# A fused perceiver layer on one core: the first queries emptied through masks, the order of the first step's products and turned tiles changed

## The chip, the cores and the metric

One core of one Trainium2 chip. The metric is device microseconds (us) of one execution of the program on that core; the times given are medians over several executions.

## What is computed

```
x  : (64, 32, 256)      ctx : (64, 257, 256)      16 heads of 16 channels
x = x + CrossAttention(LayerNorm(x), ctx)   # q, k, v projections, scores * 0.25,
                                            # sparsemax over 257 keys, then Wo
x = x + SelfAttention(LayerNorm(x))         # 32 queries, causal, softmax
x = x + TopOneExpert(LayerNorm(x))          # 8 experts, gate of the likeliest one

def sparsemax(x):                           # per row of 257 scores
    zs   = -sort(-(x - max(x)));  cssv = cumsum(zs) - 1
    k    = max(sum(zs > cssv / rho), 1);  tau = cssv[k - 1] / k
    return clip(x - tau, 0)
```

## The kernel before, in words

The 64 batches are 16 groups (`g`) of 4 (`b`); a group's 4 x 32 query rows fill the 128 partitions, and `x_sb` holds x as 16 tiles of 128x256. The threshold of sparsemax is found by Newton steps on VectorE (DVE) over rows of 257 scores, the maxima of eight first.

The program has two parts. `queries` is the first block. It loads x and the weights, takes the layer norm's statistics of all 16 tiles, normalises the first four (groups 0 to 3), turns them on TensorE (PE), and projects them to queries, 512 columns at a time in two halves `m` of the output channels. ScalarE (ACT) empties them with scale and bias to `q_t` (L174) and SP writes `q_t` out to DRAM (`queries`, L97). A block ends when all engines have reached its end, and the next begins then.

`fused_layer` is the second block and holds the rest. It is software-pipelined in steps `k` from -1 to 15, then a tail. Step `k` makes the scores of group `k+1`, the Newton steps of group `k`, weights, outputs, self-attention and experts of groups `k-1` to `k-5`. Every engine has its own order, written out by hand (`step` in each engine's function), and semaphores tie them.

What stands around the change:

- Scores of batch `b` (`scores`, L677) are PE products of 32x64 blocks of `q_bd` with the keys `k_t`. `q_bd` holds a group's queries spread in such a way that of two heads in a block of 32 channels each has its own 32 columns and zeros elsewhere (`j`, the parity of the 16-channel slice). It has two buffers, `g % 2`, zeroed in the first block. `load_queries(g)` fills one by 8 DMAs of 16 partitions each from the DRAM copy, L415; for group 0 four of them are issued by ACT (`spread_first_queries`, L1075), and `bd_in` counts them.
- `key(g, b, m)` makes the keys (L638), ACT copies them to `k_t` (L1068). `values` (L654) makes the values in one bank (`e_ps`, named `expert_ps`), which ACT empties (L1099) before the next batch's.
- `last_values` makes products of the 257th context row: one into `o_ps` (L684), which DVE spreads to `vl_wide` (`widened`), and, in the bank `e_ps`, a row of biases and turned last values (L687 to L691), which DVE spreads to `vl_heads` and copies to `row` (L1727, L1729, `lt_spread`). `row` is added to all of x once (L1706).
- The 12 later tiles (groups 4 to 15) are normalised by DVE (L1717) and turned by PE in pairs, `turn_tiles(i)` for i = 0 to 5 (L705), into `o_ps` and `e_ps` in turn; ACT copies them (`keep_tiles`, L1081) to a borrowed buffer. They become the later queries in steps 0 and 1 (`later_queries`), the first of which overwrite `q_t`.
- GpSimd (POOL) zeroes `al_wide` and `bd2` at the start of the second block (L572, L573).

In step -1, PE's order for one `b` is scores (0,b), turned tiles `b+2`, keys of the next batch; values (0,0) to (0,3) stand at its end, ahead of scores (1,0) of step 0. DVE takes the maxima (L1406) of group 0's batches 0 and 1, then adds `row` to x, then takes those of batches 2 and 3, then begins step 0 with sums (L1452) against the first guess.

## Time and profile before

| | us |
|---|---|
| median of 3 runs | 799.17 |
| lowest, highest | 792.12, 801.62 |
| the profiled execution | 794.88 |
| its span, first to last instruction | 793.1 |
| PE busy / DVE busy / ACT busy | 717.5 / 684.0 / 595.8 |
| mean granted clock of PE | 0.98 |

The profile is of one execution. PE, PEld, DVE, ACT, POOL and SP are the engines (PEld loads weights beside PE), a q behind the name is the engine's issuing of DMAs. In brackets behind a row stands the idle time before it and what ended it. "x8" is the number of instructions put together in one row. A matmul in fp32 shows as several rows of PE work, so counts in the trace are twice those in the program. The granted clock is a share of full speed, 1.00 being 2.4 GHz and 0.50 being 1.2 GHz. The chain of waits is followed back from the last instruction: at each step to what released it, or to the instruction before it on its engine.

### The profile page before, as it was taken

What the parts mean: (1) busy time and instruction counts of PE and PEld (TensorE: products, weight loads), DVE (VectorE), ACT (ScalarE), POOL (GpSimd) and SP (SyncE); (2) the same over time, 40 slices, a digit from 0 to 9 for tenths busy, and PEclk for the clock granted to TensorE, in tenths of its full rate; (3) what the DMA queues carried; (4) which work ended last, traced back from release to release, by engine and by line L of the source; (5) the groups of instructions that cost most, each with busy time, mean ns of one, the idle gap of its engine ahead of it and who ended that gap; (6) DMA issues with size and microseconds to landing.
All of it is one profiled execution on the core that took longest, in us unless ns stands there. A gap on an engine that the chain in (4) does not pass through costs nothing.

```text
span 793.1 us, 22075 instructions
## 1 busy us (share of the span) xinstructions
PE 717.5 (90%) x7295; PEld 513.6 (65%) x7295; DVE 684.0 (86%) x3011; ACT 595.8 (75%) x2010; POOL 101.7 (13%) x365
## 2 busy tenths in 40 slices
PE   4889987888999999999999999999999967988896
PEld 2566555666767777777777676777777754756552
DVE  5699999989799999999999999999999999533553
ACT  2445999889888788888879888888788867876320
POOL 1100001101102111102011111101111102110110
PEclk9999999999999999999999999999999989999998
DMA  7212152121110302030303021211200000000000
GB/s 275 51 60 69 56 173 94 51 65 19 39 44 9 79 12 76 13 78 11 79 10 78 13 73 17 57 34 15 74 11 17 13 15 15 12 13 3 8 7 17
DMA packets 73898, 36.76 MB, mean 46 GB/s; under 512 B 67305, under 2 KB 69746, under 8 KB 71602
## 3 DMA queue, kind: packets, MB, share of 16 engines
q1 hardware_dynamic: 71760, 34.03, 16.2%
q8 instruction: 61, 1.00, 0.5%
q10 hardware_dynamic: 2018, 1.25, 0.5%
q14 instruction: 59, 0.48, 0.2%
HBM read 25.55 MB, written 4.46 MB: 38 GB/s over the span
## 4 chain that ended last, share of the span: by engine, by line
PE 58%; DVE 25%; ACT 7%; issue 3%; SPq 2%; POOL 0%; DMA 0%; DVEq 0%; ACTq 0%
DVE junk_v L1452 12%; PE expert_ps L911 9%; PE quad_ps L638 8%; PE quad_ps L654 7%; PE quad_ps L749 5%; PE z_ps L803 3%; PE z_ps L824 3%; PE o_ps L764 3%; PE quad_ps L911 2%; PE quad_ps L677 2%; DVE top L1406 2%; ACT s_sb L1158 2%; PE z_ps L852 2%; PE z_ps L785 2%; PE z_ps L810 1%
## 5 line engine op out<-in xcount | busy, mean ns | idle before, releaser
L1452 DVE SCALAR_TENSOR_TENSOR junk_v<-s_sb,tau 128x257 bf16<-128x257 f32 x512 | 221.6, 481 | 1.1
L1158 ACT ACTIVATE s_sb<-s_sb,neg 128x257 f32<-128x257 f32 x256 | 133.6, 537 | 4.2 <-POOL neg L527 4.1
L1150 ACT ACTIVATE junk_a<-s_sb,neg 128x257 bf16<-128x257 f32 x256 | 128.6, 507 | 0.0
L638 PE MATMUL quad_ps<-ctx_sb,wk 128*128 128x257 f32 x448 | 109.7, 388 | 1.3 <-ACT s_sb L1107 1.3
L1452 DVE SCALAR_TENSOR_TENSOR junk_v<-s_sb,low 128x257 bf16<-128x257 f32 x256 | 109.7, 483 | 0.6
L1406 DVE MAX8 top<-s_sb 128x8 f32<-128x257 f32 x256 | 96.3, 413 | 2.4 <-ACT s_sb L1107 2.2
L911 PE MATMUL expert_ps<-f_w_exp,f_xt 128*128 128x512 f32 x192 | 96.8, 627 | 0.3 <-ACT f_xt L1221 0.3
L638 PEld LDWEIGHTS quad_ps<-ctx_sb,wk 128*128 128x128 f32 x448 | 83.1, 195 | 13.9 <-ACT s_sb L1107 3.2
L654 PE MATMUL quad_ps<-wv,ctx_sb 128*128 128x256 f32 x352 | 87.7, 392 | 1.3 <-ACT a_t L1115 1.3
L1115 ACT ACTIVATE a_t<-quad_ps 128x512 f32<-128x512 f32 x128 | 69.7, 605 | 17.4 <-PE quad_ps L749 17.3
L1107 ACT ACTIVATE s_sb<-quad_ps 128x516 f32<-128x516 f32 x128 | 70.1, 608 | 14.8 <-PE quad_ps L677 14.2
L749 PE MATMUL quad_ps<-ident,s_sb 128*128 128x128 f32 x512 | 67.6, 275 | 10.3 <-ACT s_sb L1158 5.2
L749 PEld LDWEIGHTS quad_ps<-ident,s_sb 128*128 128x128 f32 x512 | 57.7, 141 | 23.6 <-issue 13.3
L654 PEld LDWEIGHTS quad_ps<-wv,ctx_sb 128*128 128x128 f32 x352 | 63.2, 189 | 12.3 <-issue 1.6
L1158 ACT ACTIVATION_READ_ACCUMULATOR s_sb<-s_sb,neg 128x1 f32 x256 | 58.1, 227 | 0.0
L911 PEld LDWEIGHTS expert_ps<-f_w_exp,f_xt 128*128 128x128 f32 x192 | 33.1, 192 | 37.3 <-issue 31.6
L1150 ACT ACTIVATION_READ_ACCUMULATOR junk_a<-s_sb,neg 128x1 f32 x256 | 50.3, 197 | 0.0
L1068 ACT ACTIVATE k_t<-quad_ps 128x257 f32<-128x257 f32 x112 | 42.8, 394 | 7.8 <-PE quad_ps L638 7.6
L677 PE MATMUL quad_ps<-k_t,q_bd 32*64 32x258 f32 x1024 | 44.3, 401 | 4.7 <-issue 2.0
L545 POOL TENSOR_TENSOR f_var<-f_mv,f_eps 128x1 f32<-128x1 f32 x32 | 6.2, 194 | 311.5 <-DVE f_mv L1544 180.6
L764 PEld LDWEIGHTS o_ps<-a_t,v_sb 128*32 128x32 f32 x2048 | 32.3, 111 | 19.9 <-issue 18.1
L764 PE MATMUL o_ps<-a_t,v_sb 128*32 128x64 f32 x2048 | 42.7, 225 | 2.5 <-ACT o_sb L1132 2.4
(200 smaller groups left out, 1305.8 us busy)
## 6 DMA issues: line engine op xcount, KB each, us to landing
ctx_sb<-in_ctx_t SPq DMA_DIRECT2D x16, 1028.0 KB, 5.2
x_sb<-in_x SPq DMA_DIRECT2D x4, 512.0 KB, 5.7
f_w_exp<-in_w_exp SPq DMA_DIRECT2D x1, 2048.0 KB, 9.6
al_wide<-al_t SPq DMA_DIRECT2D x128, 1.0 KB
out_x<-f_acc SPq DMA_DIRECT2D x16, 128.0 KB, 3.4
q_bd<-queries SPq DMA_DIRECT2D x124, 16.0 KB, 1.9
f_bd<-f_q SPq DMA_DIRECT2D x112, 16.0 KB, 1.9
o_t<-o_sb SPq DMA_DIRECT2D x104, 16.0 KB
```

Source lines behind the costliest of these rows:

```text
L638: mm = nc.tensor.matmul(key_bank(g, m)[:, 0:LK], wk[:, c, m * P:(m + 1) * P], ctx_sb[:, g % 2, b, c, :], start=(c == 0), stop=(c == NC - 1))
L654: mm = nc.tensor.matmul(value_bank(g)[:, j * D:(j + 1) * D], ctx_sb[:, g % 2, b, c, j * P:(j + 1) * P], wv[:, c, :], start=(c == 0), stop= ...
L677: mm = nc.tensor.matmul(a_ps[64 * c:64 * c + 64, t, 0:W], q_bd[h, g % 2, c * G + b, :], k_t[h, b % 2, c, :], start=True, stop=True)
L749: mm = nc.tensor.transpose(a_ps[:, j, t * P:(t + 1) * P], s_sb[:, g % 3, b, t, j * P:(j + 1) * P], ident[:, :])
L764: mm = nc.tensor.matmul(o_ps[32 * t:32 * t + 32, c * 2 * LQ:(c + 1) * 2 * LQ], v_sb[:, g % 3, b, j, at:at + 32], a_t[:, b % 2, j, t * P + ...
L911: mm = nc.tensor.matmul(expert_ps[expert_bank(g, p)], xt2[:, g % 2, c, :], w_exp[:, c, p * 512:(p + 1) * 512], start=(c == 0), stop=(c == ...
L1107: nc.scalar.activation(s_sb[:, g % 3, b, 2 * pair:2 * pair + 2, :], a_ps[:, 2 * pair:2 * pair + 2, 0:W], ACT.Copy, bias=SHIFT).then_inc(s_ ...
L1115: nc.scalar.activation(a_t[:, b % 2, j, :], a_ps[:, j, :], ACT.Copy).then_inc(turn_kept, 1)
L1150: nc.scalar.activation(junk_a[:, r % JUNK, :], s_sb[:, g % 3, r // T, r % T, 0:LK], ACT.Relu, bias=neg4[:, g % 2, r:r + 1], accum_out=f4[: ...
L1158: ins = nc.scalar.activation(row, row, ACT.Relu, bias=neg5[:, g % 2, r:r + 1], accum_out=weight_sum[:, g % 2, r:r + 1])
L1406: ins = v.max(top[:, r, :], s_sb[:, g % 3, r // T, r % T, 0:LK])
L1452: newton.post(v.scalar_tensor_tensor(junk_v[:, r % JUNK, :], row, t[:, 0, r:r + 1], row, ALU.is_gt, ALU.mult, accum_out=total[:, 0, r:r + 1]))
```

## The change

It has four parts.

1. In `queries`, ACT empties each half `m` of the first group's queries (the first 128 columns) twice more, straight from the bank into `q_bd[:, 0]`, once per parity `j`, with scale and bias multiplied by a 0/1 mask of the 16-channel slices (`half_scale`, `half_bias`, made by DVE from `quad_mask`). The 8 DMAs for group 0 are gone, four from SP and four from ACT, with PE's wait for them.
2. The second group's queries are spread from `q_t` on chip; no wait for the DRAM copy stands before them. ACT waits for that copy before it overwrites `q_t`.
3. The two memsets of GpSimd move to the first block; there the square root for tiles 4 to 15 moves between ACT's two halves.
4. In `fused_layer`, PE makes only the first product of `last_values` before scores (0,0); the rest (`last_products`) stands behind key (0,1), and DVE spreads them (`spread_last_products`) behind the maxima of batch 0. Tiles are turned in `o_ps` alone: pairs 0 and 1 behind scores (0,2) and (0,3), pairs 2 to 5 behind values (0,0) to (0,3). DVE normalises all 12 tiles first.

PE at the start of the fused block, from key (0,0) (`z_ps<-ctx_sb,wk`) to the third scores (`quad_ps<-k_t,q_bd`), before:

```order
L638 MATMUL z_ps<-ctx_sb,wk 128x257 x4
L684 MATMUL o_ps<-wv,last 64x256 x2
L687 MATMUL expert_ps<-wo,bv_b 128x256 x2
L688 MATMUL expert_ps<-bo,ones 128x256
L691 MATMUL expert_ps<-last,wv 128x64 x4
L705 MATMUL o_ps<-ident,s_sb 128x128 x4
L705 MATMUL expert_ps<-ident,s_sb 128x128 x4
L677 MATMUL quad_ps<-k_t,q_bd 64x258 x8
L705 MATMUL o_ps<-ident,s_sb 128x128 x4
L638 MATMUL z_ps<-ctx_sb,wk 128x257 x4
L677 MATMUL quad_ps<-k_t,q_bd 64x258 x8
```

and of the change, the same place:

```order
L642 MATMUL z_ps<-ctx_sb,wk 128x257 x4
L688 MATMUL o_ps<-wv,last 64x256 x2
L681 MATMUL quad_ps<-k_t,q_bd 64x258 x8
L642 MATMUL z_ps<-ctx_sb,wk 128x257 x4
L693 MATMUL expert_ps<-wo,bv_b 128x256 x2
L694 MATMUL expert_ps<-bo,ones 128x256
L697 MATMUL expert_ps<-last,wv 128x64 x4
L681 MATMUL quad_ps<-k_t,q_bd 64x258 x8
L642 MATMUL z_ps<-ctx_sb,wk 128x257 x4
L681 MATMUL quad_ps<-k_t,q_bd 64x258 x8
L711 MATMUL o_ps<-ident,s_sb 128x128 x4
```

The first scores stand ahead of the products and of both turnings, the second scores behind the products, and the first turning behind the third scores.

PE where the values of group 0 stand (`expert_ps<-wv,ctx_sb`), before:

```order
L677 MATMUL quad_ps<-k_t,q_bd 64x258 x8
L705 MATMUL expert_ps<-ident,s_sb 128x128 x4
L638 MATMUL z_ps<-ctx_sb,wk 128x257 x4
L654 MATMUL expert_ps<-wv,ctx_sb 128x256 x16
L677 MATMUL quad_ps<-k_t,q_bd 64x258 x8
```

and of the change:

```order
L658 MATMUL expert_ps<-wv,ctx_sb 128x256 x4
L711 MATMUL o_ps<-ident,s_sb 128x128 x4
L658 MATMUL expert_ps<-wv,ctx_sb 128x256 x4
L711 MATMUL o_ps<-ident,s_sb 128x128 x4
L658 MATMUL expert_ps<-wv,ctx_sb 128x256 x4
L711 MATMUL o_ps<-ident,s_sb 128x128 x4
L658 MATMUL expert_ps<-wv,ctx_sb 128x256 x4
L711 MATMUL o_ps<-ident,s_sb 128x128 x4
L681 MATMUL quad_ps<-k_t,q_bd 64x258 x8
```

Four batches of values stood in a row; a pair of turned tiles now stands behind each, the last ahead of scores (1,0).

DVE from the start of the fused block to step 0, before:

```order
L1717 TENSOR_SCALAR s_sb<-x_sb,ln_mv,ln_root 128x256 x4
L1723 COPY vl_wide<-o_ps 64x64 x4
L1727 TENSOR_TENSOR vl_heads<-expert_ps,head_mask 128x512 x2
L1729 COPY row<-expert_ps 128x256
L1717 TENSOR_SCALAR s_sb<-x_sb,ln_mv,ln_root 128x256 x8
L1406 MAX top<-s_sb 128x8 x8
L1706 TENSOR_TENSOR x_sb<-x_sb,row 128x4096
L1406 MAX top<-s_sb 128x8 x8
L1419 TENSOR_REDUCE top_sum<-top 128x16
```

and of the change:

```order
L1726 TENSOR_SCALAR s_sb<-x_sb,ln_mv,ln_root 128x256 x12
L1732 COPY vl_wide<-o_ps 64x64 x4
L1406 MAX top<-s_sb 128x8 x4
L1719 TENSOR_TENSOR vl_heads<-expert_ps,head_mask 128x512 x2
L1721 COPY row<-expert_ps 128x256
L1406 MAX top<-s_sb 128x8 x4
L1708 TENSOR_TENSOR x_sb<-x_sb,row 128x4096
L1406 MAX top<-s_sb 128x8 x8
L1419 TENSOR_REDUCE top_sum<-top 128x16
```

The spreads and `row` moved behind the first batch's maxima, the eight later tiles ahead of everything.

The diff, cut to its core:

```diff
@@ -75,6 +75,7 @@
 x_n = sb("ln_x", [P, G, D])
+half, half_scale, half_bias = sb("q_half", [P, 2]), sb("q_half_scale", [P, 2]), sb("q_half_bias", [P, NC, 2])
@@ -102,8 +103,10 @@
         nc.gpsimd.memset(ones[:, :], 1.0).then_inc(prepared, 1)
-        nc.gpsimd.memset(q_bd[:, :, :, :], 0.0).then_inc(prepared, 1)
-        pool.wait_ge(prepared, 3)
+        nc.gpsimd.memset(q_bd[:, 1], 0.0).then_inc(prepared, 1)
+        nc.gpsimd.memset(al_wide[:, :, :, :], 0.0).then_inc(prepared, 1)
+        nc.gpsimd.memset(bd2[:, :, :, :], 0.0).then_inc(prepared, 1)
+        pool.wait_ge(prepared, 5)
@@ -145,13 +148,19 @@
         statistics(range(G, 3 * G))
+        dve.wait_ge(c_in, 32)
+        v.tensor_tensor(half[:, :], quad_mask[:, 0:2], quad_mask[:, 2:4], ALU.add).then_inc(scaled, 1)
...
         v.tensor_scalar(bq_s[:, :], bq[:, :], SCALE, None, ALU.mult).then_inc(scaled, 1)
+        dve.wait_ge(scaled, 2)
+        v.tensor_scalar(half_scale[:, :], half[:, :], SCALE, None, ALU.mult)
+        for m in range(NC):
+            ins = v.tensor_scalar(half_bias[:, m, :], half[:, :], bq_s[:, m:m + 1], None, ALU.mult)
+        ins.then_inc(scaled, 1)
...
         roots(1, G, NG)
-        dve.wait_ge(c_in, 32)
@@ -168,13 +177,18 @@
                                  ACT.Copy).then_inc(kept, 1)
-        act.wait_ge(scaled, 1)
+        act.wait_ge(scaled, 3)
...
             act.wait_ge(q_made, m + 1)
+            for j in range(2):
+                nc.scalar.activation(q_bd[:, 0, m * G:(m + 1) * G, j * LQ:(j + 1) * LQ],
+                                     q_ps[:, m, 0:P].rearrange("p (b q) -> p b q", b=G), ACT.Identity,
+                                     bias=half_bias[:, m, j:j + 1], scale=half_scale[:, j:j + 1])
...
                                  bias=bq_s[:, m:m + 1], scale=SCALE).then_inc(q_kept, 1)
-        act.wait_ge(inv_made, 2)
-        nc.scalar.activation(root[:, G:NG], inv[:, G:NG], ACT.Sqrt).then_inc(root_made, 1)
+            if m == 0:
+                act.wait_ge(inv_made, 2)
+                nc.scalar.activation(root[:, G:NG], inv[:, G:NG], ACT.Sqrt).then_inc(root_made, 1)
@@ -408,11 +420,10 @@
                 sp.wait_ge(s_made, (g - 1) * G)
-            qv = q_dram[:, g:g + 1].rearrange("p o r q -> p (o r) q")
+            qv = q_t[:, 1].rearrange("p c (b q) -> p (c b) q", b=G) if g == 1 else q_dram[:, g:g + 1].rearrange("p o r q -> p (o r) q")
...
                 j = at // DH % 2
-                if g or at < P // 2:
-                    sp.dma_start(q_bd[at:at + DH, g % 2, :, j * LQ:(j + 1) * LQ], qv[at:at + DH]).then_inc(bd_in[g % 2], 16)
+                sp.dma_start(q_bd[at:at + DH, g % 2, :, j * LQ:(j + 1) * LQ], qv[at:at + DH]).then_inc(bd_in[g % 2], 16)
@@ -459,9 +466,8 @@
+        load_queries(1)
         sp.wait_ge(q_out, 16)
-        load_queries(0)
-        load_queries(1)
@@ -569,8 +575,6 @@
             pool.sem_clear(semaphore)
-        nc.gpsimd.memset(al_wide[:, :, :, :], 0.0).then_inc(al_zeroed, 1)
-        nc.gpsimd.memset(bd2[:, :, :, :], 0.0).then_inc(bd2_zeroed, 1)
@@ -645,7 +649,7 @@
                 else:
-                    pe.wait_ge(tiles_kept, (NG - G) // 2)
+                    pe.wait_ge(lt_spread, 1)
@@ -667,8 +671,8 @@
                 pe.wait_ge(value_kept, n)
-            if b == 0:
-                pe.wait_ge(bd_in[g % 2], (g // 2 + 1) * (16 * P // DH))
+            if b == 0 and g:
+                pe.wait_ge(bd_in[g % 2], (g + 1) // 2 * (16 * P // DH))
@@ -683,6 +687,8 @@
             mm.then_inc(lv_made, 1)
+
+        def last_products():
@@ -695,14 +701,14 @@
             pe.wait_ge(normed, 2 * i + 2)
-            if i < 2:
-                pe.wait_ge((widened, lt_spread)[i], 1)
+            if i:
+                pe.wait_ge(tiles_kept, i)
             else:
-                pe.wait_ge(tiles_kept, i - 1)
+                pe.wait_ge(widened, 1)
...
                     at = (2 * i + j) * D + c * P
-                    mm = nc.tensor.transpose((o_ps, e_ps)[i % 2][:, c * D + j * P:c * D + (j + 1) * P], x_n[:, at:at + P], ident[:, :])
+                    mm = nc.tensor.transpose(o_ps[:, c * D + j * P:c * D + (j + 1) * P], x_n[:, at:at + P], ident[:, :])
@@ -917,8 +923,8 @@
                     scores(nxt, b)
-                if k == -1:
-                    turn_tiles(b + 2)
+                if k == -1 and b >= 2:
+                    turn_tiles(b - 2)
@@ -944,6 +950,8 @@
                     key(after_group, after, 1)
+                if k == -1 and b == 0:
+                    last_products()
@@ -969,12 +977,11 @@
                     values(nxt, b)
+                    turn_tiles(b + 2)
...
         last_values()
-        turn_tiles(0)
-        turn_tiles(1)
@@ -1068,17 +1075,10 @@
-        def spread_first_queries():
-            act.wait_ge(q_out, 16)
-            for at in range(P // 2, P, DH):
-                j = at // DH % 2
-                act.dma_start(q_bd[at:at + DH, 0, :, j * LQ:(j + 1) * LQ],
-                              q_dram[at:at + DH, 0:1].rearrange("p o r q -> p (o r) q")).then_inc(bd_in[0], 16)
-
...
             act.wait_ge(tiles_made, i + 1)
-            nc.scalar.activation(x_nt[i // 2][:, :, i % 2 * D:(i % 2 + 1) * D], (o_ps, e_ps)[i % 2][:, :].rearrange("p (c n) -> p c n", c=NC),
+            nc.scalar.activation(x_nt[i // 2][:, :, i % 2 * D:(i % 2 + 1) * D], o_ps[:, :].rearrange("p (c n) -> p c n", c=NC),
@@ -1087,6 +1087,8 @@
             act.wait_ge(q_made, i + 1)
+            if i == 0:
+                act.wait_ge(q_out, 16)
@@ -1240,8 +1242,8 @@
                     keep_scores(nxt, b, 1)
-                if k == -1:
-                    keep_tiles(b + 2)
+                if k == -1 and b >= 2:
+                    keep_tiles(b - 2)
@@ -1291,12 +1293,10 @@
                     keep_values(nxt, b)
+                    keep_tiles(b + 2)
...
         keep_key(0, 0, 1)
-        spread_first_queries()
-        keep_tiles(0)
-        keep_tiles(1)
@@ -1684,6 +1684,8 @@
                 j3=lambda: largest(nxt, (3,)), j5=lambda: add_bias_of_projection(first)))
+            if nxt == 0:
+                spread_last_products()
@@ -1711,23 +1713,24 @@
+        def spread_last_products():
+            dve.wait_ge(lt_made, 1)
+            for c in range(NC):
+                v.tensor_tensor(vl_heads[:, c], e_ps[:, D + c * B:D + (c + 1) * B].unsqueeze(2).to_broadcast([P, B, P // DH]),
+                                head_mask[:, :].unsqueeze(1).to_broadcast([P, B, P // DH]), ALU.mult)
+            v.tensor_copy(row[:, :], e_ps[:, 0:D]).then_inc(lt_spread, 1)
+
...
-        normalise_tiles(range(G, 2 * G))
+        normalise_tiles(range(G, NG))
...
         ins.then_inc(widened, 1)
-        dve.wait_ge(lt_made, 1)
-        for c in range(NC):
-            v.tensor_tensor(vl_heads[:, c], e_ps[:, D + c * B:D + (c + 1) * B].unsqueeze(2).to_broadcast([P, B, P // DH]),
-                            head_mask[:, :].unsqueeze(1).to_broadcast([P, B, P // DH]), ALU.mult)
-        v.tensor_copy(row[:, :], e_ps[:, 0:D]).then_inc(lt_spread, 1)
-        normalise_tiles(range(2 * G, NG))
```

Left out are the declarations (`al_wide`, `bd2` and the masks' buffers move to the first part) and the waits for the two memsets.

## Rows read from the trace of the kernel before

**Rows 1.** The page, the chain that ended last: shares of the span by engine.
```profile
...
PE 58%; DVE 25%; ACT 7%; issue 3%; SPq 2%; POOL 0%; DMA 0%; DVEq 0%; ACTq 0%
...
```

**Rows 2.** The chain of waits, 0 to 60 us: start us, us, what.
```profile
...
30.28 0.62 PE quad_ps L677 x16
...
31.48 1.75 PE z_ps L638 x8
...
33.79 0.69 PE quad_ps L677 x16
...
40.96 0.69 PE quad_ps L677 x16
...
43.99 1.74 PE expert_ps L654 x8
...
45.75 0.61 ACT v_sb L1099
...
53.76 0.62 PE quad_ps L677 x16
...
```

**Rows 3.** The timeline, all engines, 0 to 60 us: start us, us, engine, line, operation.
```profile
...
20.51 3.53 PE L638 MATMUL z_ps<-ctx_sb,wk 128*128 128x257 f32 x8 [2.38 <-PEq L88]
...
21.57 0.96 POOL L572 MEMSET al_wide<- 128x1024 f32 x1 [18.87 <-remote]
...
23.97 1.16 PE L684 MATMUL o_ps<-wv,last 128*64 128x256 f32 x4
...
24.47 1.41 ACTq L1075 DMA_DIRECT2D q_bd<-queries  x3
...
25.06 1.13 PE L687 MATMUL expert_ps<-wo,bv_b 128*128 128x256 f32 x4
...
27.89 1.29 DVE L1727 TENSOR_TENSOR vl_heads<-expert_ps,head_mask 128x512 f32<-128x512 f32 x2 [2.11 <-PE expert_ps L691]
...
29.65 0.63 PE L705 MATMUL expert_ps<-ident,s_sb 128*128 128x128 f32 x4 [1.36 <-DVE row L1729]
...
```

**Rows 4.** Windows of 1 us: PE, PEld, DVE, ACT, POOL busy, granted clock, DMA.
```profile
...
21.00:22.00 1.00, 1.00 (x4) 0.81 (x3) 1.00 (x3) 0.00 (x0) 0.42 (x1) 0.50 0.04 8
...
24.00:25.00 1.00, 1.00 (x5) 0.51 (x4) 0.00 (x0) 0.48 (x2) 0.00 (x0) 0.91 0.24 37
...
```

**Rows 5.** The timeline of DVE, 30 to 46 us.
```profile
...
35.82 1.41 DVE L1406 MAX8 top<-s_sb 128x8 f32<-128x257 f32 x4 [2.19 <-ACT s_sb L1107]
37.15 4.40 DVE L1706 TENSOR_TENSOR x_sb<-x_sb,row 128x4096 f32<-128x4096 f32 x1
41.47 2.93 DVE L1406 MAX8 top<-s_sb 128x8 f32<-128x257 f32 x8
44.44 0.29 DVE L1419 TENSOR_REDUCE top_sum<-top 128x16 f32<-128x128 f32 x1
...
```

**Rows 6.** The timeline, all engines, the end of the query block.
```profile
...
18.17 0.69 ACT L174 ACTIVATE q_t<-q_ps,bq_s 128x512 f32<-128x512 f32 x1 [2.01 <-PE q_ps L191]
...
18.88 0.33 SPq L97 DMA_DIRECT2D queries<-q_t  x1
...
19.70 0.28 DVE L155 TENSOR_REDUCE head_mask<-ident 128x8 f32<-128x128 f32 x1
...
```

**Rows 7.** Line L1717, 15 to 40 us: ns min/median/max, first and last start.
```profile
...
L1717 DVE TENSOR_SCALAR s_sb<-x_sb,ln_mv,ln_root x12: 402/406/2230, 20.5 to 31.7; 128x256 f32<-128x256 f32 x12
...
```

**Rows 8.** The page, DMA issues: KB each, median us to landing.
```profile
...
q_bd<-queries SPq DMA_DIRECT2D x124, 16.0 KB, 1.9
...
```

**Rows 9.** The timeline of DVE, 58 to 66 us.
```profile
...
61.44 0.25 DVE L1466 RECIPROCAL inv<-tau 128x16 f32<-128x16 f32 x1
...
```

**Rows 10.** The chain of waits again, 53 to 80 us and 140 to 232 us.
```profile
...
60.49 1.10 ACT s_sb L1107 x2
...
156.84 1.74 PE quad_ps L638 x8
...
160.46 0.61 ACT f_q L1173 x2
...
```

More of the change, by code:

```diff
@@ L58, in queries @@
 def queries(nc, a, x_sb, ident, quad_mask, wk, wv, wo, bk, early, q_bd, q_dram, ctx_sb, ctx_in, q_out):
-    wq, bq_s, bv_b, bo, ones, last, vl_wide, vl_heads, head_mask, mv, root, q_t = early.values()
+    wq, bq_s, bv_b, bo, ones, last, vl_wide, vl_heads, head_mask, mv, root, q_t, al_wide, bd2 = early.values()
     with ExitStack() as ctx:
@@ L217, in build @@
                 ("vl_wide", [B, T, D]), ("vl_heads", [P, NC, B, P // DH]), ("head_mask", [P, P // DH]), ("ln_mv", [P, NG, 2]),
-                ("ln_root", [P, NG]), ("q_t", [P, G, NC, P]))}
+                ("ln_root", [P, NG]), ("q_t", [P, G, NC, P]), ("al_wide", [P, 4, NC, P]), ("bd2", [P, NC, G, T * LQ]))}
             q_bd = sb("q_bd", [P, 2, NC * G, 2 * LQ])
@@ L309, in fused_layer @@
         al_t = sb("al_t", [G * T, P])
-        al_wide = sb("al_wide", [P, 4, NC, P])
         o_sb = sb("o_sb", [P, NC * G, 2 * LQ])
@@ L333, in fused_layer @@
         q2, k2, v2 = sb("f_q", [P, NC, P]), sb("f_k", [P, NC, P]), sb("f_v", [P, G, D])
-        bd2 = sb("f_bd", [P, NC, G, T * LQ])
         s2 = sb("f_s", [P, T * G, LQ])
@@ L346, in fused_layer @@
         ok, least, least_all = sb("ok", [P, ROWS]), sb("least", [P, 1]), sb("least_all", [1, 1])
-        wq, bq_s, bv_b, bo, ones, last_in, vl_wide, vl_heads, head_mask, ln_mv, ln_root, q_t = early.values()
+        wq, bq_s, bv_b, bo, ones, last_in, vl_wide, vl_heads, head_mask, ln_mv, ln_root, q_t, al_wide, bd2 = early.values()
         borrowed = w_exp[:, :, :].rearrange("p c n -> p (c n)")
@@ L385, in fused_layer @@
         top_made, d4_made, checked = sem("top_made"), sem("d4_made"), sem("checked")
-        pool_first, al_zeroed, bd2_zeroed = sem("pool_first"), sem("al_zeroed"), sem("bd2_zeroed")
+        pool_first = sem("pool_first")
         dve_waited, dve_newton, dve_guess = sem("dve_waited"), sem("dve_newton"), sem("dve_guess")
@@ L429, in spread_last @@
                     sp.wait_ge(act_bank_emptied, ACT_USES["last", g] + 1)
-                    if g == 0:
-                        sp.wait_ge(al_zeroed, 1)
                     first = g % 4 * (G * P // DH)
@@ L441, in spread_queries @@
                     sp.wait_ge(act_bank_emptied, ACT_USES["qk", g] + 1)
-                    if g == 0:
-                        sp.wait_ge(bd2_zeroed, 1)
                     for at in range(0, P, DH):
```

## The prediction, made before the changed kernel ran

> **What bounds the kernel now.** I read the chain of waits over the whole span first. It spends 58% on PE and 25% on DVE [rows 1], so one number for a bound hides an order in time. Read piece by piece from the start, it is PE's until the first scores of group 1 are kept. There, near 61.6, the chain passes to DVE, and by 156.84 it is back on PE [rows 10]. No piece of it starts at a fixed time: each is released by work before it. So what is saved before 61.6 should be saved at the end, if both engines that meet there come earlier.
>
> They do meet there. PE's side is the copy of scores (1,1), 60.49 + 1.10 = 61.59, and DVE's reciprocal, the last thing ahead of its first maximum of group 1, runs from 61.44 for 0.25 [rows 9, 10]. An edit that helps one of them alone gives about 0.2 us. I need the shift of both.
>
> Then the timeline of the start. PE stands still for 1.36 us until DVE has written `row`, turns the second pair of tiles at 29.65 [rows 3], and only then issues the first scores, at 30.28. From there one batch takes 3.5 to 3.6 us (33.79 to 40.96 holds two, 3.59 each): scores 0.62, a turning 0.59, keys 1.75, and the rest, some 0.6, a wait for ACT's copy of the keys. The values take 2.68 us a batch (45.73 to 53.76 holds three), of which about 0.65 is a wait for ACT's copy, 0.61 and the hand-over [rows 2]. DVE takes the maxima of batch 1 at 35.82, adds `row` to x at 37.15, and takes batches 2 and 3 from 41.47 to 44.44, where the first step's own work begins [rows 5]. The clock is the third thing: PE idles from about 18.1 to 20.51, runs at 0.50 of its clock (1.2 GHz) in 21 to 22, and at 0.91 in 24 to 25, on its way to full (2.4 GHz) [rows 4].
>
> **The query block.** ACT gains four copies of 128x128 into `q_bd`, two per half of the output channels. The nearest row is the later copy of queries, two in 0.61 us, 0.31 each [rows 10]. The first pair and the q_t copy behind it run while PE makes the second product, which arrives at 18.17 [rows 6]. The second pair does not hide: q_t would end at 18.17 + 0.61 + 0.69 = 19.47 instead of 18.86. In exchange the square root for the later 12 tiles moves ahead of the second pair, so DVE's five small operations behind it, today ending at 19.98, end near 18.1. SP's issue of the query store then ends last: 19.47 + 0.02 + 0.33 = 19.82 [rows 6]. Today PE starts 0.53 behind the last engine's end (20.51 - 19.98), so it would start at 20.35: **0.15 us earlier**. With ACT copies of 0.36 it would be 0.05. The four small new DVE operations on masks come ahead of the inputs of that root, but ACT takes it only behind its first three copies, so there is room. GpSimd's two memsets, one from 21.57 with 0.96 us [rows 3], move to the start, where DVE still waits for x.
>
> In the fused block today one normalisation took 2.23 us where the median of the twelve is 0.41 [rows 7]; the two memsets ran from 21.57, in the same stretch [rows 3]. That stall of 1.8 us goes, but it was hidden: behind the first four tiles DVE waits for the first last-value product, which PE ends near 25.1 [rows 3]. Now all twelve come first, and at 0.41 or less each they end by 25.3, ahead of the first maxima at 27. I count 0. The Trainium skill (SBUF — State Buffer, "Who interferes with whom") has it that a single-input fp32 operation of this kind and a GpSimd operation take an exclusive lock in turn; by that rule the row is this block, and the sum stays as it is.
>
> **The first scores.** PE's order is now key (0,0), the first last-value product, scores (0,0). The first two take 20.51 to 25.06 before, thus 20.36 to 24.91 [rows 3]. Keys end 1.1 us before that and are kept while the product runs, so scores (0,0) start at 24.91, where today they start at 30.28: **5.37 earlier**. What stood between, 5.22 us from 25.06, was the wait for `row` of 1.36, two turnings (0.63 and 0.59), and so 2.64 of products. The mask copies matter only because of this: today the queries of group 0 come by DMAs, the last of them whose issue ends at 25.88 [rows 3] with a median of 1.9 to landing [rows 8], thus 27.8; today that hides behind the stall.
>
> **Given back at once.** The products (2.64 us) will stand behind key (0,1): scores (0,1) at 24.91 + 0.62 + 1.75 + 2.64 = 29.92, today 33.79: **3.87 earlier**. Scores (0,2) follow a batch without turning (3.59 less 0.59): 32.92. The next batch has one: scores (0,3) at 36.51. From scores (0,3) to the first values is 3.03 (40.96 to 43.99), so values start at 39.54, **4.45 earlier** [rows 2].
>
> **Between the values.** Four turnings of 0.59 to 0.63 go where PE waits 0.65 for ACT's copy [rows 2, 3]. ACT has room: values copy 0.61, tile copy 0.60, period 2.68. Three turnings are hidden, the fourth stands before scores (1,0): 53.76 - 4.45 + 0.59 = 49.90, **3.86 earlier**. If each hidden one slips by 0.2, 0.6 of that goes.
>
> **DVE.** Its products are ready at 24.91 + 0.62 + 1.75 + 2.83 = 30.11 (2.83 from 25.06 to 27.89 today), and the spreads and `row` take at most 1.76 (27.89 until PE is released at 29.65), to 31.87. Maxima of batch 1 follow its scores by 2.03 us (33.79 to 35.82): 31.95, so `row` is just out of the way. Then 1.33 to the addition (33.28), 4.32 to the next maximum (37.60), 2.97 for the last two batches: first step at 40.57, today 44.44: **3.87 earlier** [rows 2, 5]. Scores of batch 3 are kept near 38.5 and their maxima begin at 39.1, so these don't gate.
>
> Both engines arrive 3.9 earlier at 61.6, and the sum is -3.9 us. SP's queue only gets shorter there (8 issues before the last values' store instead of 12). The wait of ACT for the query store before it overwrites `q_t` stands near 65 us and the store is issued at 19.8; were it ever late, key copies would stand behind it in ACT's queue and PE would wait for those.
>
> Span 793.1, time of that execution 794.88: less 3.9 it is 791.0. The median of the runs shown is 799.17 (792.12 to 801.62), 4.3 above that execution, so I forecast 799.17 - 3.9 = **795.3**. Bounds of the sum itself: 0.1 less for the block's start and 0.6 less for slipping turnings, 3.2; above, 1.78 more if the clock does not fall in key (0,0) (3.53 us there, 1.75 later [rows 2, 3]), 5.7.
>
> **Rivals.**
> - *The shift is given back later.* After 156.84 PE carries the chain, and a stretch where DVE, ACT or SP's issues meet could be late for a reason of its own. For it: the chain changes engine often between 157 and 232. Against it: no piece waits for a fixed time. Result 799.2.
> - *The clock, against us.* PE's order at the start is another, its waits fall elsewhere, and the reduced rate lasts beyond 25. Place: scores (0,0) to scores (1,0). PE's work there is 2.64 + 4 x 0.62 + 4 x 1.75 + 6 x 0.59 + 4 x 1.75 = 22.7 us at full clock, and it doubles: 799.2 + 22.7 - 3.9 = 818.0; if it lasts for the first half only, 11.3 - 3.9 = 7.4 more than today, 806.6. It decides from 3.9 us of such work done at 1.2 GHz. Against it: PE waits less between the first product and 31 us than it does today, and the clock comes back during the product behind key (0,0), work that stays as it is [rows 4].
> - *The clock, for us.* It does not fall in key (0,0), since the idle time before it is 0.15 shorter: 5.7 gained, 793.5.
> - *The masks do nothing.* If scores (0,0) were held by something that I have missed until 27.8 (the landing of today), scores (0,1) would start at 27.8 + 0.62 + 1.75 + 2.64 = 32.8 and the gain would be 1.0: 798.2. I see no such wait; I count this with the first rival.
>
> The Trainium skill (TensorE: Matmul & The Clock Gate, "What's actually happening") says that the reduced rate is the default and that activity releases it. By that rule the idle 2.3 us ahead of the block still costs the low stretch, and it speaks against hopes of the third rival. The trace agrees as far as it goes: 0.50 in 21 to 22, behind an idle stretch of 2.38 us [rows 3, 4].
>
> **Chances.** Forecast 0.68 (own range 792.5 to 798, given how far runs of one kernel lie apart, 9.5 us). Given back, 0.17. Clock against, 0.07. Clock for us, 0.08. A range for 8 in 10 takes in the spread of the runs on both sides: 788.5 to 800.8. Two per cent is 16 us, about what a measurement of this kernel can tell from no change; the whole stretch that the change touches is 34 us long. So faster by over 2% is 0.02 (runs, not the change), slower by over 2% 0.04 (the clock for most of the stretch), within 0.94.
>
> **What would show it.** In the profile of the changed kernel: PE's first key at about 20.4; scores (0,0) at 24.9 without a wait behind the first product; scores (0,1) at 29.9; first values at 39.5, the turned tiles in their gaps with periods still of 2.7; DVE's first step at 40.6; DVE's first maximum of group 1 at 57.7. The first PE piece that now stands at 156.84 should stand near 152.9, and the span be 789.2. Wrong would be: ACT's first-block copies at 0.5 each, granted clock under 0.9 after 25, a period of values above 2.9, or any of these right and the span still at 793.

## The result, and the profile after

The changed kernel's median is **792.48 us** (785.33 to 797.45, 12 runs), that of the kernel before on the same chip 797.34 us (792.12 to 801.62, 12 runs). The ratio is 0.9936, with a 95% interval of 0.9907 to 0.9966, so 5.1 us less (2.7 to 7.4), where 3.9 was forecast. A repeat (below) gave 0.9966 (0.9935 to 0.9996), 2.7 us less (0.3 to 5.2). The intervals overlap from 2.7 to 5.2. Ratios leave out slow executions, those over 1.5% above the fastest of the same kernel: one of the change here, and three of the kernel before in the repeat, one of them at 861.96.

The profiled execution of the changed kernel took 796.97 us, with a span of 795.2. That is more than the 793.1 of the profiled execution before, though the medians say the opposite. So the two traces have to be compared piece by piece. First the start, the timeline of after, all engines (start us, us, engine, line, operation):

```profile
...
15.47 0.81 ACT L184 ACTIVATE q_bd<-q_ps,q_half_bias,q_half_scale 128x128 f32<-128x128 f32 x2 [4.00 <-PE q_ps L205]
16.17 0.69 ACT L187 ACTIVATE q_t<-q_ps,bq_s 128x512 f32<-128x512 f32 x1
...
20.46 3.35 PE L642 MATMUL z_ps<-ctx_sb,wk 128*128 128x257 f32 x8 [2.27 <-PEq L89]
...
23.74 1.34 PE L688 MATMUL o_ps<-wv,last 128*64 128x256 f32 x4
...
25.01 0.69 PE L681 MATMUL quad_ps<-k_t,q_bd 32*64 32x258 f32 x16
...
30.08 0.69 PE L681 MATMUL quad_ps<-k_t,q_bd 32*64 32x258 f32 x16
30.19 1.29 DVE L1719 TENSOR_TENSOR vl_heads<-expert_ps,head_mask 128x512 f32<-128x512 f32 x2 [1.76 <-PE expert_ps L697]
30.70 1.60 PEld L642 LDWEIGHTS z_ps<-ctx_sb,wk 128*128 128x128 f32 x8 [0.39 <-issue]
30.71 2.00 PE L642 MATMUL z_ps<-ctx_sb,wk 128*128 128x257 f32 x8
...
32.12 1.41 DVE L1406 MAX8 top<-s_sb 128x8 f32<-128x257 f32 x4 [0.30 <-ACT s_sb L1109]
...
33.27 0.69 PE L681 MATMUL quad_ps<-k_t,q_bd 32*64 32x258 f32 x16 [0.56 <-ACT k_t L1075]
33.45 4.41 DVE L1708 TENSOR_TENSOR x_sb<-x_sb,row 128x4096 f32<-128x4096 f32 x1
...
33.90 0.66 PE L711 MATMUL o_ps<-ident,s_sb 128*128 128x128 f32 x4
...
34.29 1.61 PEld L642 LDWEIGHTS z_ps<-ctx_sb,wk 128*128 128x128 f32 x8
34.40 1.90 PE L642 MATMUL z_ps<-ctx_sb,wk 128*128 128x257 f32 x8
...
39.73 1.89 PE L658 MATMUL expert_ps<-wv,ctx_sb 128*128 128x256 f32 x8
...
40.51 0.29 DVE L1419 TENSOR_REDUCE top_sum<-top 128x16 f32<-128x128 f32 x1
...
42.30 1.99 PE L658 MATMUL expert_ps<-wv,ctx_sb 128*128 128x256 f32 x8 [0.25 <-ACT v_sb L1101]
...
50.02 0.69 PE L681 MATMUL quad_ps<-k_t,q_bd 32*64 32x258 f32 x16
...
50.92 1.10 PE L723 MATMUL o_ps<-wo,vl_heads 128*128 128x256 f32 x4 [0.21 <-ACT f_w_exp L1081]
...
```

The reader is to see four things. The wait for `row` of 1.36 us [rows 3] is gone, and scores (0,0) stand right behind the first product at 25.01, 5.2 us before their old place. Of the old wait for ACT's copy between values, some 0.65, 0.25 is left, with a turning in it, and the period is 2.57, then 2.68 (the last values stand at 47.66). DVE's step 0 begins at 40.51 for 44.44 [rows 5]. And a small wait is new: the products behind scores (1,0) wait 0.21 for the copy of the last pair of tiles.

The windows of the same stretch (PE, PEld, DVE, ACT, POOL busy, granted clock, DMA):

```profile
...
21.00:22.00 1.00, 1.00 (x4) 0.78 (x3) 1.00 (x4) 0.00 (x0) 0.21 (x4) 0.50 0.86 317
...
25.00:26.00 1.00, 1.00 (x19) 0.58 (x19) 0.61 (x4) 0.20 (x1) 0.00 (x0) 1.00 0.19 24
...
27.00:50.00 23.00, 21.12 (x145) 15.86 (x144) 20.57 (x68) 11.10 (x31) 0.00 (x0) 1.00 0.06 12
...
```

The clock is at 0.50 (1.2 GHz) in 21 to 22, as before [rows 4], and back at 1.00 (2.4 GHz) from 25 on.

The row of line L1726 in the same trace (ns min/median/max, first and last start) and, on the page, the queries' DMAs:

```profile
...
L1726 DVE TENSOR_SCALAR s_sb<-x_sb,ln_mv,ln_root x12: 409/410/415, 20.9 to 24.4; 128x256 f32<-128x256 f32 x12
...
```
```profile
...
q_bd<-queries SPq DMA_DIRECT2D x112, 16.0 KB, 1.9
...
```

The one normalisation of 2.23 us [rows 7] is gone, together with the memsets beside it. The queries' DMAs are 112 for 124 [rows 8]: the 4 that SP issued for group 0 are gone, and 8 of group 1 read `q_t` now.

Then the chain of waits of after, at the end of step 0's first half and where the chain is back on PE:

```profile
...
57.56 0.46 issue
58.02 0.43 DVE top L1406
...
153.37 1.74 PE quad_ps L642 x8
...
```

Before, DVE's reciprocal at 61.44 [rows 9] was followed by the first maximum of group 1 at 61.61, in the timeline of DVE:

```profile
...
61.61 0.38 DVE L1406 MAX8 top<-s_sb 128x8 f32<-128x257 f32 x1
...
```

Now the reciprocal is at 57.52 (3.92 earlier), and 0.46 us of "issue" stand before the maximum at 58.02 (3.59 earlier). The piece of 156.84 [rows 10] is at 153.37: 3.47 earlier.

The prediction has PE and DVE meet at this maximum. They do not. `largest` makes the first four maxima of a group wait for the scores of its batch 0, and those of scores (1,1) are asked for only four maxima later. The timeline of after has both copies, of scores (1,0) and then of scores (1,1):

```profile
...
50.82 1.09 ACT L1109 ACTIVATE s_sb<-quad_ps 128x516 f32<-128x516 f32 x2
...
57.08 1.09 ACT L1109 ACTIVATE s_sb<-quad_ps 128x516 f32<-128x516 f32 x2
...
```

The first ends at 51.91, 6.1 us before the maximum, and the second at 58.17, when the maximum at 58.02 has begun. That the second ended at 61.59 before, 0.02 ahead of the maximum [rows 10], was a coincidence, and the chain of waits took it for the releaser. DVE's own timeline shows no idle time put down to another engine from step 0 (44.44, now 40.51) to the point near 153 where the chain goes to PE. So the shift of step 0 on DVE is what is carried on, whatever PE gains beside it.

What sets step 0 is scores (0,1). It follows them by 10.43 us in nine of the twelve traces, those below included (30.08 to 40.51 here), and by 10.65 or 10.66 in the three with the turned tiles behind every batch's scores (the kernel before twice, masks alone), whose last eight maxima take 2.93 us for 2.71.

Then the long way. Start of DVE's first operation (`top_sum<-top`) in five of the 16 steps, us, from the timelines of DVE; "again" is a second profiled execution of the same kernel:

| | key (0,0) | step 0 | step 1 | step 4 | step 5 | step 15 | span | span less step 15 |
|---|---|---|---|---|---|---|---|---|
| before | 20.51 | 44.44 | 76.33 | 176.30 | 217.47 | 639.79 | 793.1 | 153.3 |
| before again | 20.21 | 44.19 | 76.08 | 176.70 | 218.41 | 640.83 | 799.6 | 158.8 |
| after | 20.46 | 40.51 | 72.79 | 172.81 | 212.33 | 634.70 | 795.2 | 160.5 |
| after again | 19.12 | 37.54 | 69.81 | 169.78 | 212.22 | 634.51 | 785.6 | 151.1 |

After is 3.93 ahead at step 0, 3.54 at step 1, 3.49 at step 4, then 5.14 at step 5 and 5.09 at step 15, and 2.1 behind at the end. One kernel run twice shows swings of the same size: 5.5 us in the tail for before, 9.4 for after, and 2.9 between steps 4 and 5 for after. The windows of 640 to 800 us say what these are (PE, PEld, DVE, ACT, POOL busy, granted clock, DMA); before, before again, after, after again:

```profile
...
640.00:800.00 160.00, 124.86 (x1259) 83.44 (x1257) 87.68 (x305) 82.88 (x276) 19.58 (x75) 0.93 0.05 10
...
```
```profile
...
640.00:800.00 160.00, 130.20 (x1264) 86.16 (x1262) 88.69 (x307) 83.22 (x278) 20.29 (x78) 0.91 0.05 11
...
```
```profile
...
640.00:800.00 160.00, 129.30 (x1211) 85.72 (x1211) 82.92 (x281) 79.64 (x266) 19.55 (x74) 0.89 0.04 9
...
```
```profile
...
640.00:800.00 160.00, 120.06 (x1211) 80.08 (x1211) 82.62 (x280) 79.44 (x265) 19.32 (x74) 0.95 0.04 9
...
```

The tail of 153.3, 158.8, 160.5 and 151.1 us goes with a clock of 0.93, 0.91, 0.89 and 0.95: the lower the clock, the longer the tail, in the order of the clock and not of the kernel. From 260 to 640 us, where the clock is 1.00 in all four, each of steps 6 to 13 takes 42.3 to 42.4 us. So the profiled span of after says nothing against the change; it fell on an execution with much low clock.

### The profile page after: what moved, and what is told of

Read it like the earlier page. It is cut to its first block, busy times and chain, and to the rows that moved or that the text cites. A ratio compares the mean times of both kernels' runs of the same rounds, so it can differ in the third digit from the quotient of the medians.

```text
span 795.2 us, 22074 instructions
## 1 busy us (share of the span) xinstructions
PE 723.0 (91%) x7295; PEld 517.2 (65%) x7295; DVE 683.1 (86%) x3015; ACT 597.1 (75%) x2014; POOL 101.9 (13%) x365
## 4 chain that ended last, share of the span: by engine, by line
PE 57%; DVE 27%; ACT 6%; issue 3%; SPq 3%; DMA 0%; POOL 0%; DVEq 0%; ACTq 0%
DVE junk_v L1452 13%; PE expert_ps L917 9%; PE quad_ps L642 7%; PE quad_ps L658 7%; PE quad_ps L755 5%; PE z_ps L809 4%; PE z_ps L830 4%; PE quad_ps L917 3%; PE o_ps L770 3%; DVE top L1406 2%; ACT s_sb L1160 2%; PE quad_ps L681 2%; PE z_ps L858 2%; PE z_ps L791 2%; PE z_ps L816 1%
## 5 line engine op out<-in xcount | busy, mean ns | idle before, releaser
L770 PE MATMUL o_ps<-a_t,v_sb 128*32 128x64 f32 x2048 | 42.3, 223 | 2.5 <-ACT o_sb L1134 2.4
```

The costliest lines, as they stand in the source:

```text
L770: mm = nc.tensor.matmul(o_ps[32 * t:32 * t + 32, c * 2 * LQ:(c + 1) * 2 * LQ], v_sb[:, g % 3, b, j, at:at + 32], a_t[:, b % 2, j, t * P + ...
```

## The experiments

The theory after the result: the change gives 3.9 us at step 0, about 0.4 is lost by the end of step 0, and the rest of the difference between two traces is the clock. The kernels below take the change apart, and test the 0.4 and the clock. All were compared with the kernel before on the same chip; those that ran once give one time, and executions of one kernel lie some 10 us apart, so they are read from the trace. "Behind the key" is the time from the start of key (0,0), which takes out that the block starts at 19.0 to 21.1 in different executions.

**Masks alone.** The queries are emptied through masks, but the fused block keeps its old order.

```diff
-                if k == -1 and b >= 2:
-                    turn_tiles(b - 2)
+                if k == -1:
+                    turn_tiles(b + 2)
...
+        turn_tiles(0)
+        turn_tiles(1)
```

> The change with the old order of the fused block (products and turned tiles ahead of the first scores, turned tiles behind each batch's scores). Theory (the masks pay only because the new order asks for the queries early; what held the first scores was the wait for row): scores (0,0) start within 0.2 us of the kernel before (30.1 to 30.3), DVE's step 0 at 44.2 to 44.5, step 2 at 108.7 to 109.0. Rival (the spreading by DMA held the first scores): scores (0,0) earlier by 1 us or more, and step 0 with it.

Measured: 803.55 us (span 801.7, mean clock 0.970). Scores (0,0) at 30.09, step 0 at 44.32, which is 23.93 behind the key, as before (23.93). The masks alone give nothing. The moved memsets, which this kernel has too, give nothing either: the first four normalisations take 1.38 us for 3.20, and step 0 stays.

**Order alone.** The queries come by DMA, as before, into the new order.

```diff
-            for j in range(2):
-                nc.scalar.activation(q_bd[:, 0, m * G:(m + 1) * G, j * LQ:(j + 1) * LQ],
...
+            if b == 0:
+                pe.wait_ge(bd_in[g % 2], (g // 2 + 1) * (16 * P // DH))
```

> The change with group 0's queries spread by 8 DMAs through DRAM as before, the new order kept. Theory: scores (0,0) wait for the last of those DMAs, issued by ACT behind its key copies, and start near 27.1 instead of 25.0; the block itself starts some 0.7 us earlier than in the changed kernel, since ACT has four copies less (key (0,0) at 19.7). DVE's step 0 at 42 to 43, so of the 3.9 us of the change about 1.8 are left. Rival (the masks do nothing): step 0 at 40.5 or, by the earlier start, 39.8.

Measured: 791.81 us (span 790.0). The timeline of PE in this kernel:

```profile
...
19.04 1.98 PE L640 MATMUL z_ps<-ctx_sb,wk 128*128 128x257 f32 x8 [1.56 <-PEq L89]
20.94 1.08 PE L686 MATMUL o_ps<-wv,last 128*64 128x256 f32 x4
24.63 0.69 PE L679 MATMUL quad_ps<-k_t,q_bd 32*64 32x258 f32 x16 [2.61 <-DMA q_bd<-queries]
25.26 3.22 PE L640 MATMUL z_ps<-ctx_sb,wk 128*128 128x257 f32 x8
28.27 1.54 PE L691 MATMUL expert_ps<-wo,bv_b 128*128 128x256 f32 x4
...
```

PE waits 2.61 us for the DMA, and the clock, full in key (0,0), falls in key (0,1) behind that wait: 3.22 where at full clock it takes 2.00, and 1.54 for 1.02 in the product behind it (both of the warm kernel below), so 1.74 us. Scores (0,0) come 5.59 behind the key, where 7.4 were expected. Step 0 is 22.79 behind the key; before it was 23.93, in the change 20.05. Key (0,0) ran at full clock here and not in those two, which is worth 1.63 (the warm kernel below) and is taken back by the 1.74. So the order alone gives some 1.1 of 3.9, the masks alone 0, and the rest only both together: each removes one of two waits that end one after the other.

**Turned tiles alone.** The kernel before, with only pairs 2 to 5 moved between the values.

```diff
-                if k == -1:
-                    turn_tiles(b + 2)
...
                     values(nxt, b)
+                    turn_tiles(b + 2)
```

> The kernel before with one part of the change: turned pairs 2 to 5 stand behind the four batches of values instead of behind the four batches' scores; queries, products and pairs 0 and 1 as before. Theory (without a turning a batch of scores follows the last by 3.19 us instead of 3.59, and the values hide the turnings in ACT's gap): values period 2.68 still; DVE waits for batch 1 only, then is busy with row, so step 0 comes 0.4 us earlier (23.5 us behind the first key instead of 23.93), PE's scores (1,0) 1.0 us earlier. Rival (the turnings lengthen the values): period above 2.8 and step 0 or scores (1,0) no earlier.

Measured: 800.88 us (span 799.0, clock 0.972). The timeline of PE, then that of DVE:

```profile
...
42.09 1.89 PE L654 MATMUL expert_ps<-wv,ctx_sb 128*128 128x256 f32 x8
43.81 0.60 PE L705 MATMUL o_ps<-ident,s_sb 128*128 128x128 f32 x4
44.66 1.99 PE L654 MATMUL expert_ps<-wv,ctx_sb 128*128 128x256 f32 x8 [0.25 <-ACT v_sb L1098]
...
52.38 0.69 PE L677 MATMUL quad_ps<-k_t,q_bd 32*64 32x258 f32 x16
...
```
```profile
...
36.59 4.41 DVE L1704 TENSOR_TENSOR x_sb<-x_sb,row 128x4096 f32<-128x4096 f32 x1
40.91 2.72 DVE L1404 MAX8 top<-s_sb 128x8 f32<-128x257 f32 x8
43.66 0.29 DVE L1417 TENSOR_REDUCE top_sum<-top 128x16 f32<-128x128 f32 x1
...
```

First values 1.73 earlier than before (42.09 for 43.82 in the same view), scores (1,0) 1.31 earlier (52.38 for 53.69), but step 0 only 0.78 earlier (43.66 for 44.44 [rows 5]): scores (0,1) come 0.56 earlier (33.23 for 33.79), DVE's addition of `row` with them, as long as it was, and the last eight maxima take 2.72 us for 2.93. Of each figure 0.14 is the earlier start of key (0,0), 20.37 for 20.51; without it step 0 gains 0.64 and scores (1,0) 1.17, where 0.4 and 1.0 were expected. Step 4 is 0.69 earlier, so what is carried is DVE's gain, and PE's further gain is worth nothing here, as DVE does not wait for scores (1,0).

**Where the 0.4 goes: PE's side?** The last products of group 1 move from behind scores (1,0) to behind scores (1,1), so that these come earlier.

```diff
+                if k == 0 and b == 1:
+                    project_last(1)
...
-                if k == 0 and b < 2:
+                if k == 0 and b == 1:
```

> The changed kernel with the second pair of last-value products (project_last(1)) behind scores (1,1) instead of ahead. In the changed kernel DVE is free at 57.6 and takes the first maximum of group 1 at 58.0, so PE's side came 0.4 us later than DVE's. Theory (the two sides meet there, PE's is now late): DVE's step 1 comes 0.3 to 0.45 us earlier than in the changed kernel (72.4 instead of 72.8), and the steps behind it too. Rival (the 0.4 us are lost elsewhere, on DVE itself): step 1 stays at 72.8.

Measured: 794.35 us. Step 0 (41.11 to 73.44) is 32.33 long, as in the change (32.28), and before it was 31.89. Scores (1,1) came 0.86 us nearer to the key (56.01 - 21.05 = 34.96, for 56.28 - 20.46 = 35.82), and nothing changed. An earlier PE does not help, as the first maximum does not wait for these scores. The loss is on DVE itself.

**Where the 0.4 goes: DVE's stream?** The change has 4 more DVE instructions ahead of the fused block. Here 24 more stand there, which write a scratch tile.

```diff
+        for n in range(24):
+            v.memset(pad[:, n:n + 1], 0.0)
         statistics(range(G))
```

> The changed kernel with 24 memsets of one column on DVE while it waits for x at the very start; nothing reads them. In every run with the new query block DVE stands 0.25 us behind the first reciprocal of the second Newton round in step 0, for nothing that the profile shows, and step 0 lasts 32.27 us instead of 31.89 in the kernel before, even with the old order and with PE's side earlier. Theory (the stall sits at a place in DVE's instruction stream, which the 4 new instructions moved by 4): with 24 more it is not before the first maximum any more, and step 0 lasts 31.9 us or has its gap at another instruction. Rival (it belongs to the maximum or to what it waits for): the gap stays where it is, step 0 at 32.27.

Measured: 788.52 us, step 0 is 31.89 long. The timeline of DVE, first of the change, then of this kernel:

```profile
...
57.52 0.25 DVE L1466 RECIPROCAL inv<-tau 128x16 f32<-128x16 f32 x1
58.02 0.43 DVE L1406 MAX8 top<-s_sb 128x8 f32<-128x257 f32 x1 [0.24 <-issue]
...
```
```profile
...
54.63 0.25 DVE L1469 RECIPROCAL inv<-tau 128x16 f32<-128x16 f32 x1
54.80 0.38 DVE L1409 MAX8 top<-s_sb 128x8 f32<-128x257 f32 x1
...
```

From reciprocal to maximum 0.50 us there, 0.17 here. Over all traces: the seven with exactly 4 more instructions (the change twice, masks alone, order alone, later last products, and the warm kernel below twice) have a step 0 of 32.26 to 32.33; the five with none more or 28 more (before twice, tiles alone, this one and the last below) have 31.89 to 31.91. The clock does not matter for it: the change has 32.28 with the clock low in key (0,0) and 32.27 with it full. So the stall goes with the number of DVE's instructions ahead. Why is not shown. The four came with new buffers for the masks and the 24 with a scratch tile, so other places in memory are a rival that no run separates from the place in the instruction stream; and that it is the fetching of instructions was not shown either: the profile says only "issue".

**The clock at the start.** Two more matmuls, into a bank that nobody reads, stand behind the last product of queries, so that PE idles less ahead of key (0,0).

```diff
+        for c in range(NC):
+            nc.tensor.matmul(turned_ps[:, c, :], wq[:, c, 0:P], x_nt[:, c, :], start=True, stop=True)
```

> The changed kernel with two more matmuls of 128x512 behind the query projection, into banks that nobody reads, so that PE idles about 0.6 us instead of 2.3 us at the border of the two blocks. Theory (the low clock in key (0,0) follows that idle time): the granted clock stays 1.00 from 18 to 30, key (0,0) takes 1.75 to 1.95 us instead of 3.35, DVE's step 0 comes near 39.0 instead of 40.5 and the execution is 1.5 us shorter than the changed kernel's. Rival (the clock falls for another reason, or the extra work only delays the border): key (0,0) still 3.3 to 3.5 us, step 0 at 40.5 or later.

Measured: 789.83 us (786.44 to 791.52, 12 runs) against 794.07 before, ratio 0.9944 (0.9923 to 0.9966). The timeline of PE in this kernel, then in the second execution of the change:

```profile
...
17.37 1.88 PE L208 MATMUL ln_ps<-x_nt,wq 128*128 128x512 f32 x4
19.80 1.98 PE L644 MATMUL z_ps<-ctx_sb,wk 128*128 128x257 f32 x8 [0.55 <-PEq L89]
...
```
```profile
...
19.12 1.97 PE L642 MATMUL z_ps<-ctx_sb,wk 128*128 128x257 f32 x8 [2.26 <-PEq L89]
...
```

With PE busy until 0.55 us before, key (0,0) runs at full clock, and step 0 stands 18.42 behind the key instead of 20.05. The added work does not delay the border: from the end of the queries' product (17.53) to key (0,0) it is 2.27 us, as without it. But the unwarmed change ran at full clock too in its second execution, behind the same idle time (2.26 for 2.27). The last five rows of the queries' product show what was different, first in the change, then in its second execution:

```profile
...
14.31 3.89 PE L205 MATMUL q_ps<-x_nt,wq 128*128 128x512 f32 x5
...
```
```profile
...
14.43 2.43 PE L205 MATMUL q_ps<-x_nt,wq 128*128 128x512 f32 x5
...
```

In the first, rows stand 0.85 us apart to the end, in the second 0.43 from 14.98 on: the two levels of the clock, though the granted clock of that stretch is given as 1.00 in both. Of the five traces with 2.26 or 2.27 us of idle time, the clock held in the two whose product had reached the full level early (2.43 us, and 2.69 in the 24 instructions) and fell in the three where it came late (3.89, 3.67 in masks alone, 4.84 for six rows in later last products). In the warm kernel's second execution it also came late (3.47), and behind 0.55 us of idle time it held. So in that trace the two matmuls did what they were put there for. Why it comes early in one execution and late in another is not shown.

**The change and the warm kernel side by side, and the kernel before once more,** without an edit, on one chip.

> The changed kernel once more, beside the next one on the same chip. Theory (the change gives 3.5 us, and the rest of a difference between two profiled executions is where TensorE's clock falls): DVE's step 1 again within 0.3 us of 72.8 relative to a first key at 20.5, steps 6 to 15 again 42.33 us each, while step 4 to 5 and the tail behind step 15 (160.5 us in the first profile, 153.3 in the kernel before) may come out by several us otherwise. Rival (the longer tail belongs to the changed order): the tail is 160 us again.

> The kernel with two more matmuls at the border of the blocks once more, beside the changed kernel on one chip. Theory: key (0,0) at full clock again (1.98 us), step 0 again 1.6 us nearer to the first key, and the median 1.6 us (0.5 to 2.7) below the changed kernel's. Rival (what is won at the start is lost in low stretches of the clock behind it, as step 4 to 5 in its first profile suggests): the two medians within 0.5 us.

> The kernel before once more. Theory: step 0 at 44.4 for a first key at 20.5 and 31.89 us long again, steps 6 to 15 at 42.33 us each; the low stretches of the clock between 160 and 225 us and in the tail fall elsewhere, and with them alone the span moves. Rival (the clock's low stretches belong to the kernel's order and repeat): steps 3 to 5 and the tail as in the first profile within 0.3 us.

Measured: the change 792.12 us (787.46 to 796.42, 12 runs), ratio 0.9966 (0.9935 to 0.9996); the warm kernel 790.57 us (787.71 to 794.58, 12 runs), ratio 0.9947 (0.9914 to 0.9981); before 794.57 us in the median, its profiled execution 801.42. The traces of the change and of the kernel before are in the table above. Steps and tails came out as expected, except that steps 0 and 1 of the change stood 1.6 us nearer to its key, for the clock. The warm kernel's median is 1.55 us below the change's, with intervals that overlap: of the size of the 1.63 that it gains at step 0, but not shown by the times.

**Warm and shifted together.** Both edits, the two matmuls and the 24 instructions.

> The changed kernel with both additions: two more matmuls at the border of the blocks and 24 memsets on DVE while it waits for x. Theory (the parts add up): step 0 18.4 us behind the first key, 31.9 us long, clock 1.00 in key (0,0); median 5.2 us below the kernel before (ratio 0.993 to 0.994), of which 3.5 are the change's, 1.2 to 1.6 the clock's in the first key, 0.4 the stall's. Rival (the stall moves to another place that costs as much, or the start's gain is lost behind it): no better than 0.9955.

Measured: 789.29 us (785.1 to 791.86, 7 runs) against 794.64 before, ratio **0.9938** (0.9923 to 0.9954). Windows of 20 to 25 us, of the change and of this kernel:

```profile
...
20.00:25.00 5.00, 4.54 (x12) 2.78 (x12) 3.97 (x12) 0.95 (x4) 0.21 (x4) 0.66 0.40 123
...
```
```profile
...
20.00:25.00 5.00, 5.00 (x36) 3.38 (x35) 4.59 (x17) 2.44 (x9) 0.21 (x4) 1.00 0.32 80
...
```

The clock is 1.00 for 0.66, step 0 is 18.42 behind the key and 31.91 long: both edits do in the trace what they do apart, 2.0 us together. In time, its interval lies within that of the change (0.9907 to 0.9966), so no version is shown to beat it.

## Why the prediction was right, and where it was not

The forecast was 795.3, the median is 792.48, within the range of 788.5 to 800.8 and 0.02 outside the narrower one of 792.5 to 798. Of the 2.8 between them 1.8 is the median of before, 797.34 over 12 runs where the 3 runs at hand said 799.17; 1.0 is the size of the effect (the medians lie 4.86 apart), which is less than the interval's half-width (2.3). The traces show 3.5 to 3.9 us that the change itself gives; that the medians lie so near to that is in part luck.

- **Block start, 20.35.** It came at 20.46, for an ACT copy of 0.35 and not 0.31 (15.47 to 16.17 for two), as the bound of 0.36 said. Between executions with these masks it moves from 19.12 to 21.05, mostly with the level of the clock in the queries' product, and stays 2.26 or 2.27 behind that product's end. Neither figure can be told from the times.
- **Scores (0,0) at 24.91.** 25.01. The masks are needed for this and do nothing else, as the text had it: masks alone 0, order alone 1.1.
- **Scores (0,1) at 29.92, first values at 39.54, scores (1,0) at 49.90.** 30.08, 39.73, 50.02. Like for like in the timeline they came 3.71, 4.09 and 3.67 earlier (from 33.79, 43.82 and 53.69), for 3.87, 4.45 and 3.86 in the sum. Two terms were off. Scores (0,1) were 0.16 late, 0.10 of which is the block's start. A batch without turning was put at 3.59 less 0.59 = 3.00 and took 3.19 (30.08 to 33.27), so taking a turning out saves 0.40, and putting the fourth one ahead of scores (1,0) costs 0.42 for 0.59, which gives 0.17 back.
- **Turned tiles between values hidden.** Periods were 2.57 and 2.68, as before (43.82 to 46.40, then 2.68); nothing slipped; the allowance of 0.6 wasn't needed. The tiles alone gave PE 1.3, and 0.8 to the step.
- **DVE's step 0 at 40.57.** 40.51, in part by luck: the last eight maxima began 0.17 late (37.77 for 37.60) and took 2.74 to step 0 for 2.97. The stall of one normalisation went and was worth nothing, as counted.
- **First maximum of group 1 at 57.7.** 58.02, and this is the step that failed, in two ways. Its mechanism was wrong: "they do meet there" took PE's copy of scores (1,1) for a wait of DVE, which waits only for scores (1,0), kept 6 us before. That cost nothing, since DVE's shift was forecast by itself (3.87, it was 3.93 and 3.92 at the reciprocal). "An edit that helps one of them alone gives about 0.2" would not hold for one that helps DVE alone. And a stall on DVE takes 0.3 to 0.4 of the shift, so that 3.5 is carried on to step 4. No row of before could price that.
- **Span 789.2.** 795.2 in one execution, 785.6 in the next. The sign for "wrong" that was put down, a span still at 793 with every step in place, was a bad one: the tail alone differs by 9.4 us between two executions of the changed kernel.
- **The clock, for us.** Its reason, idle time shorter by 0.15, is not what decides: at 2.26 or 2.27 the clock fell in three traces and held in two, by when the queries' product had reached the full level. The text took 2.3 us of idle time to cost the low stretch; in those two it did not. Where it held, step 0 was 1.63 nearer to the key, for 1.78 in the sum, and the block started up to 1.34 earlier besides (19.12 for 20.46), since the product ended earlier. So this rival is part of the same kernel's executions, its 793.5 is nearer to the median than the forecast, and some of the 5.1 may be its doing. The three traces of the old query block all had the level late (3.82, 3.65 and 3.42 us for the five rows), but that is too few to say that the change brings it earlier.
- **Given back later, and the clock against us.** Neither: steps 1 to 4 keep the 3.5, and the clock was 1.00 from 25 to 50 us. In the order-alone kernel the second did occur in small, 1.74 us behind a new wait of 2.61.

What stays open: why the stall sits at that place, and what decides when the clock reaches its full level in the queries' product, and its level in the tail.

## What to carry to other kernels

Where two waits stand one behind the other, price an edit to each alone and both together: here 0 and 1.1 apart, 3.9 together. Where a chain of waits passes from one engine to another with both ending within some 0.2 us, look up in the kernel what the instruction waits for before both are priced: here DVE never waited for what PE's side ended with. Before a trace is held against a change of 0.5%, profile the same kernel twice and compare piece by piece up to the stretch where the clock leaves 1.00; the order of two spans can be the reverse of that of the medians.

## What the runs showed of the hardware that was not expected

- With four more instructions on an engine, 40 us earlier and themselves hidden, one later instruction cost 0.38 us more (0.33 ahead of it, 0.05 in it), and with 28 more it did not (7 traces against 5). New buffers came with both.
- With the same 2.26 to 2.27 us of idle time before it, one product ran at either level of the clock in different executions (1.97 or 3.35 us): at the full one where the work ahead of the idle time had reached it early (five rows in 2.43 or 2.69 us), at the low one where it had not (3.67 or 3.89). After 1.88 us more of work and 0.55 of idle time it ran at the full one in all three traces.
- A turning, a row of 0.66 us, between scores and keys costs 0.40: the keys behind it take 1.90 for 2.00, and their first weights are loaded 0.11 before their first product (34.29 and 34.40) where they otherwise come with it (30.70 and 30.71).
